# Two-layer transformer with experts: sorted results weighted and scattered by block, with two changed block boundaries

## The chip, the cores and the metric

The program runs on one core of one Trainium2 chip as a single launch. The metric is the device time of one execution in microseconds (us): the median of several executions. The profile is of one execution, and its span runs from the first to the last instruction that the profiler saw.

## The reference

The reference computes two layers over 4 sequences of 512 tokens with 256 features, all in float32. Layer 0 is attention with a feed-forward layer of 16 experts (four per token), layer 1 a gated convolution with a small MLP and a feed-forward layer of two experts, of which each token takes one. What the change touches is the last of these and the end of layer 0's experts:

```
logits = x @ gate_w.T                      # 2 experts
probs  = softmax(logits);  sel = argmax(probs)
top_w  = probs[sel]
h = silu(x @ w_gate[sel].T) * (x @ w_up[sel].T)      # 256 -> 1024
y = h @ w_down[sel].T                                # 1024 -> 256
out = x_before + gb * (top_w * y)
```

## The kernel before, in words

The program is a row of blocks. Within one, each engine (SyncE or SP for loads and stores, GpSimd or POOL, ScalarE or ACT, VectorE or DVE, TensorE or PE) has an instruction list of its own in a fixed order, written out by hand, and semaphores tie the lists together. At a block's end all engines meet in a barrier. `recycle()` (line 110) then clears the semaphores on GpSimd and meets again; it is called behind the routed experts, but not between the last two blocks. GpSimd has a drain ahead of the block-end barrier, one ahead of the clear and one ahead of the barrier behind it.

`routed_experts` (from line 1289) is the end of layer 0: it takes 79 blocks of 128 sorted rows. A row has 256 features, its weight and its destination (`ROW` = 258). `destination` (line 1400) reads weight and destination out of the loaded block, ScalarE scales the result (line 1386), and GpSimd scatters it (line 1354). GpSimd then waits until the scatters have landed, and the block ends. `gated_conv` begins with plain loads of those results (line 1556): four loads of 512 KB for each of the four sequences.

`mlp_and_dispatch` (from line 1864) ends with the sorting of layer 1: for each of the four sequences VectorE works out the weight (`choose`, line 2110) and the slot of each token (line 2118), and GpSimd scatters four tiles of 128 rows to `d_sorted` (line 1979).

`sorted_experts` (from line 2196) takes the 17 blocks of 128 sorted rows (2,048 tokens and up to one block of padding), and each in 4 steps over 256 of the 1,024 hidden columns. `steps` (line 2225) gives each engine's order: at each step of the program it calls the engine's stages with their lags. TensorE transposes a block of rows (line 2360), multiplies it with gate and up weights (lines 2415 to 2417), transposes h (line 2383) and multiplies it with the down weights (lines 2400 to 2403). Every operand is split in a high and a low part: ScalarE copies the high part, VectorE subtracts for the low one. For the down weights that is line 2279 and line 2313, ahead of everything else on these engines. In the trace the split down weights have the name x_w. SP loads the eight pieces of the down weights first (line 2237), through two buffers, then three blocks of rows (line 2242), and then by turns a block of rows and a store of a result (line 2246). Results are stored in sorted order.

At the end GpSimd gathers the result rows back into the order of tokens in 16 indirect loads (line 2271). VectorE multiplies each tile of 128 rows with the tokens' weight and with gb (line 2342), adds two tiles at a time to X (line 2347), and SP stores them (line 2262).

## Time and profile before

| | |
|---|---|
| median of 3 executions | 1209.13 us (1208.3 to 1211.52) |
| the profiled execution | 1206.37 us, its span 1204.6 us |
| TensorE busy | 954.6 us, 79% of the span |
| VectorE, ScalarE, GpSimd busy | 740.9, 651.9, 455.8 us |
| mean granted TensorE clock | 0.886 of full speed |

The profile's page gives each engine's busy time and, in 40 slices of about 30 us, where it is busy. The other views are of the trace: busy time by stretch, the order of time (start, duration, engine, line, operation, in brackets the idle time ahead of it and what ended that), the waits of a queue, and the transfers with the time from issue to landing. A busy share over the whole span says little here, as the stages have different limits.

### The profile page before, as it was taken

The numbers are of one execution on the slowest core, as the hardware profiler recorded it, in microseconds if no ns is written. First come the engines' busy times: TensorE is split into PE (matmuls) and PEld (weight loads), VectorE is DVE, ScalarE is ACT, GpSimd is POOL, SyncE is SP. The second block draws the span as 40 slices with busy tenths as digits, with TensorE's granted clock in tenths as the row PEclk, the third lists the DMA queues.
The fourth block names the chain that finished last, engine by engine and source line by source line (L and its number), as shares of the span: only waits on it lengthen the run. The fifth ranks groups of instructions, "written<-read, shape, count | busy, mean of one in ns | idle before, by whom it ended". The sixth has DMA issues, their size and how long they took to land. (4 is left out here: it accounts for less than half of the span.)

```text
span 1204.6 us, 21432 instructions
## 1 busy us (share of the span) xinstructions
PE 954.6 (79%) x5454; PEld 797.4 (66%) x5454; DVE 740.9 (62%) x1891; ACT 651.9 (54%) x1697; POOL 455.8 (38%) x634
## 2 busy tenths in 40 slices
PE   6681989999988768699999904897899825999980
PEld 2570778888876656589999803676677614888870
DVE  4860889999975755495555428984466633433433
ACT  3652999999972454386666514696343213333330
POOL 3373556666650577124444414755001220000005
PEclk9796899999997778899999956899899957999995
DMA  6066443333404424193444274100413012010004
GB/s 240 26 227 209 107 100 94 91 93 91 93 10 138 148 101 173 56 321 120 123 126 125 97 243 145 70 1 1 136 53 96 23 65 70 27 34 29 28 18 139
DMA packets 112395, 123.10 MB, mean 102 GB/s; under 512 B 46912, under 2 KB 85440, under 8 KB 112184
## 3 DMA queue, kind: packets, MB, share of 16 engines
q1 hardware_dynamic: 102920, 97.98, 27.3%
q0 software_dynamic: 8560, 23.06, 5.3%
q10 hardware_dynamic: 832, 1.05, 0.3%
q8 instruction: 40, 0.66, 0.2%
q14 instruction: 43, 0.35, 0.1%
HBM read 77.72 MB, written 44.32 MB: 101 GB/s over the span
## 5 line engine op out<-in xcount | busy, mean ns | idle before, releaser
L717 ACT ACTIVATE PR<-PS,nmax 128x128 f32<-128x128 f32 (+3 forms) x256 | 135.6, 552 | 9.1 <-DVE nmax L758 8.1
L758 DVE TENSOR_REDUCE nmax<-PS 128x1 f32<-128x128 f32 (+3 forms) x256 | 113.3, 481 | 39.2 <-PE PS L661 33.7
L635 POOL TENSOR_SCALAR PR<-PR,rinv 128x128 f32<-128x128 f32 (+3 forms) x256 | 132.1, 538 | 0.0
L1354 POOL DMA_INDIRECT r_results<-r_y,r_to x79 | 75.9, 961 | 112.1 <-DVE r_to L1409 76.9
L660 PE MATMUL PS<-K,Q 128*128 128x128 f32 (+3 forms) x256 | 83.6, 386 | 29.7 <-PEq L138 25.9
L766 DVE TENSOR_TENSOR PTlo<-PS,PThi 128x512 fp32r<-128x512 f32 (+1 forms) x192 | 103.0, 590 | 2.9 <-ACT PThi L727 2.9
L727 ACT ACTIVATE PThi<-PS 128x512 fp32r<-128x512 f32 (+1 forms) x192 | 96.8, 546 | 4.6 <-PE PS L673 4.6
L2271 POOL DMA_INDIRECT x_yg<-x_results,d_slots x16 | 17.5, 1094 | 196.0 <-DMA x_results<-x_y 191.5
L673 PE MATMUL PS<-ident,PR 128*128 128x128 f32 x640 | 86.0, 280 | 3.6 <-DVE PTlo L766 3.0
L2324 DVE TENSOR_TENSOR x_h<-PS,x_sg 128x256 f32<-128x256 f32 x68 | 28.9, 425 | 92.7 <-ACT x_sg L2293 92.7
L689 PE MATMUL PS<-PThi,V 128*128 128x512 f32 (+3 forms) x256 | 84.5, 343 | 1.2 <-DVE PTlo L766 0.5
L2293 ACT ACTIVATE x_sg<-PS 128x256 f32<-128x256 f32 x68 | 26.2, 385 | 97.9 <-PE PS L2417 97.9
L689 PE MATMUL PS<-PTlo,V 128*128 128x512 f32 (+3 forms) x256 | 75.5, 321 | 0.0
L673 PEld LDWEIGHTS PS<-ident,PR 128*128 128x128 f32 x640 | 68.8, 142 | 9.6 <-DVE PTlo L766 5.5
L949 POOL DMA_INDIRECT r_sorted<-o_hrow,o_slots x64 | 63.8, 997 | 28.7 <-issue 18.1
L1398 DVE TENSOR_TENSOR r_xlo<-PS,r_xhi 128x256 fp32r<-128x256 f32 x79 | 33.4, 423 | 66.1 <-ACT r_xhi L1369 63.9
L660 PEld LDWEIGHTS PS<-K,Q 128*128 128x128 f32 x256 | 51.0, 203 | 32.1 <-issue 29.3
L2415 PE MATMUL PS<-r_wlo,r_xhi 128*128 x158 | 59.8, 378 | 2.1 <-issue 1.8
L1369 ACT ACTIVATE r_xhi<-PS 128x256 fp32r<-128x256 f32 x79 | 30.4, 385 | 56.6 <-PE PS L2417 53.9
L661 PE MATMUL PS<-maskb,identb 128*128 128x128 bf16 x256 | 60.3, 235 | 0.0
L717 ACT ACTIVATION_READ_ACCUMULATOR PR<-PS,nmax 128x1 f32 x256 | 58.6, 229 | 0.0
L2401 PE MATMUL PS<-x_w,x_hhi 128*128 (+1 forms) x136 | 57.2, 438 | 0.1
(369 smaller groups left out, 3070.7 us busy)
## 6 DMA issues: line engine op xcount, KB each, us to landing
r_xg<-r_sorted SPq DMA_DIRECT2D x79, 129.0 KB
r_wst<-in_routed SPq DMA_DIRECT2D x16, 608.0 KB, 5.3
K<-k_parts SPq DMA_DIRECT2D x120, 64.0 KB, 1.8
v_parts<-vp SPq DMA_DIRECT2D x4, 1024.0 KB, 7.2
V<-v_parts SPq DMA_DIRECT2D x64, 64.0 KB, 2.1
mlp_st<-r_results SPq DMA_DIRECT2D x8, 512.0 KB, 7.9
c_yg<-r_results SPq DMA_DIRECT2D x8, 512.0 KB
mlp_st<-in_up SPq DMA_DIRECT2D x8, 512.0 KB, 3.5
```

Source lines behind the costliest of these rows:

```text
L635: pool.tensor_scalar(PR[:, e % 4, i, 0:w], PR[:, e % 4, i, 0:w], rinv[:, e % 4, i:i + 1], 1.0, ALU.mult, ALU.mult).then_inc(norm_done, 1)
L660: pe.matmul(k.PS[:, i, 0:w], Q4[u][:, s // 2, P * i:P * i + P], K4[u][:, s, 0:w], start=True, stop=False)
L661: pe.matmul(k.PS[:, i, w - P:w], k.identb[:], k.maskb[:], start=False, stop=True).then_inc(s_ready, 1)
L673: ins = pe.transpose(k.PS[:, 4 + bank, at % 512:at % 512 + P], PR[:, (e - TRANS) % 4, i, P * j:P * j + P], k.ident[:])
L689: ins = pe.matmul(O[:, P * j:T], V4[u][:, j, s, :], pt[:, ge % 2, PT_AT[j]:PT_AT[j] + w], start=(s == 0 and j == 0 and part == 0), stop=(s ...
L717: act.activation(PR[:, e % 4, i, 0:w], k.PS[:, i, 0:w], ACT.Exp, bias=nmax[:, e % 4, i:i + 1], accum_out=rsum[:, e % 4, i:i + 1]).then_inc ...
L727: act.activation(PThi[:, e % 2, at:at + w], k.PS[:, 4 + n, 0:w], ACT.Copy).then_inc(hi_done, 1)
L758: dve.tensor_reduce(nmax[:, e % 4, i:i + 1], k.PS[:, i, 0:P * (i + 1)], AX_X, ALU.max, negate=True).then_inc(max_done, 1)
L766: dve.tensor_tensor(PTlo[:, (e - LO) % 2, at:at + w], k.PS[:, 4 + n, 0:w], f32(PThi[:, (e - LO) % 2, at:at + w]), ALU.subtract).then_inc(l ...
L949: pool.indirect_dma_start(out=d.sorted, out_offset=bass.IndirectOffsetOnAxis(ap=slots[:, b * TT + t, choice:choice + 1], axis=0), in_=hrow ...
L1354: pool.indirect_dma_start(out=d.results, out_offset=bass.IndirectOffsetOnAxis(ap=to[:, i % TO_LANES:i % TO_LANES + 1], axis=0), in_=y[:, i ...
L2415: pe.matmul(out, x_hi, w_lo, start=first, stop=False)
```

## The change

- The block of `routed_experts` is opened without GpSimd's drain at its end. The drains around the clearing of the semaphores, in `recycle`, stay.
- A sorted row of layer 1 gets the form that layer 0 has: 258 columns, the last two its weight and its token number; the fill of unused rows carries a number beyond all tokens.
- SP waits for the sorted rows and loads three blocks of them first, then the down weights, in eight loads without waits between them (their staging lies in the tile that takes the results at the end), then the other blocks. ScalarE and VectorE split the down weights in four parts, one in each of the first four steps, and TensorE waits for a part when it needs it.
- VectorE reads weight and destination out of each block (`destination`), ScalarE and VectorE scale the result with it, and GpSimd scatters it to its token's row; padding rows go to spare rows. A load of a block waits also until weight and destination of the block three before have been read.
- At the end SP waits for the scatters and loads four batches of rows, 512 KB each, with plain loads; VectorE multiplies two tiles at a time with gb and adds them.

```diff
-        block = c.enter_context(nc.Block())
+        block = c.enter_context(nc.Block(no_gpsimd_drain=True))
...
-        self.sorted = k.dram("d_sorted", [L1_BLOCKS * P, D])
+        self.sorted = k.dram("d_sorted", [L1_BLOCKS * P, ROW])
...
-        h = k.sb(n("h"), [P, 2, TT, D], F32, c)
+        hrow = k.sb(n("h"), [P, 2, TT, ROW], F32, c)
+        h = hrow[:, :, :, 0:D]
...
+            pool.memset(zero[:, 0:D + 1], 0.0).then_inc(zero_set, 1)
+            pool.memset(zero[:, D + 1:ROW], NOWHERE).then_inc(zero_set, 1)
...
-                                            in_=h[:, b % 2, t, :], in_offset=None).then_inc(d.scattered[b], 16)
+                                            in_=hrow[:, b % 2, t, :], in_offset=None).then_inc(d.scattered[b], 16)
...
-                own.link(dve.tensor_tensor(d.weight[:, cols], mx[:], sm[:], ALU.mult))
+                own.link(dve.tensor_tensor(hrow[:, b % 2, :, D], mx[:], sm[:], ALU.mult))
+                own.link(dve.tensor_copy(hrow[:, b % 2, :, D + 1], d.token[:, cols]))
...
-        results = k.dram("x_results", [N * P, D])
+        results = k.dram("x_results", [B * T + 2 * P, D])
-        w2st, w2 = sb("w2st", [2, 2, D]), sb("w2", [L1_EXPERTS, FC, 2, D], F32R)
+        w2st = yg[:].rearrange("p (c e f) d -> p c e f d", c=C, e=L1_EXPERTS)
...
             def load_down(i):
-                if i >= 2:
-                    sp.wait_ge(w2_done, i - 1)
-                sp.dma_start(w2st[:, i % 2], down_d[i // (FC // 2), :, 2 * (i % (FC // 2)):2 * (i % (FC // 2)) + 2, :]).then_inc(w2_in[i % 2], 16)
+                for e in range(L1_EXPERTS):
+                    sp.dma_start(w2st[:, i, e], down_d[e, :, 2 * i:2 * i + 2, :]).then_inc(w2_in[i], 16)
             def load_block(i):
                 if i >= 3:
                     sp.wait_ge(xT_ready, i - 2)
+                    sp.wait_ge(to_done, 2 * (i - 2))
                 sp.dma_start(xg[:, i % 3, :], d.sorted[i * P:(i + 1) * P, :]).then_inc(x_in[i % 3], 16)
-            def store_block(i):
-                sp.wait_ge(y_done, i + 1)
-                sp.dma_start(results[i * P:(i + 1) * P, :], y[:, i % 2, :]).then_inc(y_out[i % 2], 16)
-            for i in range(PARTS):
-                load_down(i)
-            sp.dma_start(gb[:], row_set(k, 5, slice(1, 2))).then_inc(gb_in, 16)
             for b in range(B):
                 sp.wait_ge(d.scattered[b], 16 * TT)
             for i in range(3):
                 load_block(i)
-            for i in range(N):
-                if i + 3 < N:
-                    load_block(i + 3)
-                store_block(i)
+            for i in range(C):
+                load_down(i)
+            sp.dma_start(gb[:], row_set(k, 5, slice(1, 2))).then_inc(gb_in, 16)
+            for i in range(3, N):
+                load_block(i)
+            for i in range(2):
+                sp.wait_ge(y_out[i], 16 * ((N + 1 - i) // 2))
+            for b in range(B):
+                rows = results[b * T:(b + 1) * T, :].rearrange("(t p) d -> p t d", p=P)
+                sp.dma_start(yg[:, b * TT:(b + 1) * TT, :], rows).then_inc(y_back[b], 16)
...
         def _(pool):
+            pool.iota(spare[:], pattern=[[P, 2]], base=B * T, channel_multiplier=1, allow_small_or_imprecise_dtypes=True).then_inc(spare_set, 1)
+            for i in range(N):
+                pool.wait_ge(to_done, 2 * (i + 1))
+                pool.wait_ge(y_done, i + 1)
+                pool.indirect_dma_start(out=results, out_offset=bass.IndirectOffsetOnAxis(ap=to[:, i % 4:i % 4 + 1], axis=0),
+                                        in_=y[:, i % 2, :], in_offset=None).then_inc(y_out[i % 2], 16)
             for i in range(2):
                 pool.wait_ge(y_out[i], 16 * ((N + 1 - i) // 2))
-            for b in range(B):
-                for t in range(b * TT, (b + 1) * TT):
-                    pool.indirect_dma_start(out=yg[:, t, :], out_offset=None, in_=results,
-                                            in_offset=bass.IndirectOffsetOnAxis(ap=d.slots[:, t:t + 1], axis=0)).then_inc(y_back[b], 16)
...
+            def down_weights(s):
+                if s < C:
+                    act.wait_ge(w2_in[s], 16 * L1_EXPERTS)
+                    act.activation(w2[:, :, 2 * s:2 * s + 2, 0, :], w2st[:, s], ACT.Copy).then_inc(w2_hi, 1)
...
-                    act.activation(yr[:, i % 2, :], k.PS[:, Y[i % 2], D:2 * D], ACT.Copy).then_inc(yr_done, 1)
-            steps((-2, block_hi), (0, silu), (1, split_h), (3, result))
+                    act.wait_ge(to_done, 2 * (i + 1))
+                    act.activation(yr[:, i % 2, :], k.PS[:, Y[i % 2], D:2 * D], ACT.Copy, scale=share[:, i % 4:i % 4 + 1]).then_inc(yr_done, 1)
+            steps((-2, block_hi), (0, silu), (0, down_weights), (1, split_h), (3, result))
...
+            def down_weights(s):
+                if s < C:
+                    dve.wait_ge(w2_hi, s + 1)
+                    f = slice(2 * s, 2 * s + 2)
+                    dve.tensor_tensor(w2[:, :, f, 1, :], w2st[:, s], f32(w2[:, :, f, 0, :]), ALU.subtract).then_inc(w2_done, 1)
...
+            def destination(s):
+                if s % C == 0:
+                    i = s // C
+                    dve.wait_ge(x_in[i % 3], 16 * (i // 3 + 1))
+                    if i == 0:
+                        dve.wait_ge(spare_set, 1)
+                    if i >= 4:
+                        dve.wait_ge(y_done, i - 3)
+                        dve.wait_ge(y_out[i % 2], 16 * (i // 2 - 1))
+                    dve.tensor_copy(share[:, i % 4:i % 4 + 1], xg[:, i % 3, D:D + 1]).then_inc(to_done, 1)
+                    dve.tensor_tensor(to[:, i % 4:i % 4 + 1], xg[:, i % 3, D + 1:ROW], spare[:, i % 2:i % 2 + 1], ALU.min).then_inc(to_done, 1)
...
-                    dve.tensor_tensor(y[:, i % 2, :], k.PS[:, Y[i % 2], 0:D], yr[:, i % 2, :], ALU.add).then_inc(y_done, 1)
-            steps((-2, block_lo), (0, times), (1, split_h), (3, result))
+                    dve.scalar_tensor_tensor(out=y[:, i % 2, :], in0=k.PS[:, Y[i % 2], 0:D], scalar=share[:, i % 4:i % 4 + 1], in1=yr[:, i % 2, :],
+                                             op0=ALU.mult, op1=ALU.add).then_inc(y_done, 1)
+            steps((-2, block_lo), (-1, destination), (0, times), (0, down_weights), (1, split_h), (3, result))
             dve.wait_ge(gb_in, 16)
             for b in range(B):
-                dve.wait_ge(y_back[b], 16 * TT)
-                for t in range(b * TT, (b + 1) * TT):
-                    dve.scalar_tensor_tensor(out=yg[:, t, :], in0=yg[:, t, :], scalar=d.weight[:, t:t + 1], in1=gb[:, b, :],
-                                             op0=ALU.mult, op1=ALU.mult).then_inc(scaled, 1)
+                dve.wait_ge(y_back[b], 16)
                 for g in range(2):
                     tiles = slice(b * TT + 2 * g, b * TT + 2 * g + 2)
-                    dve.wait_ge(scaled, b * TT + 2 * g + 2)
+                    dve.tensor_tensor(yg[:, tiles, :], yg[:, tiles, :], gb[:, b, :].unsqueeze(1).to_broadcast([P, 2, D]), ALU.mult).then_inc(scaled, 1)
+                for g in range(2):
+                    tiles = slice(b * TT + 2 * g, b * TT + 2 * g + 2)
+                    dve.wait_ge(scaled, b * 2 + g + 1)
                     dve.tensor_tensor(k.X[:, tiles, :], k.X[:, tiles, :], yg[:, tiles, :], ALU.add).then_inc(x_done, 1)
...
-                    pe.wait_ge(w2_done, PARTS)
+                    pe.wait_ge(w2_done, s + 1)```

The first place is SP's list at the start of the sorted experts and up to its end; x_w2st is the staging of the down weights, x_xg a block of rows, gb the gates. Before:

```order
L2237 DMA x_w2st<-in_down 128x512 x8
L2249 DMA x_gb<-mod_rows 128x4x256
L2242 DMA x_xg<-d_sorted 128x256 x4
L2246 DMA x_results<-x_y 128x256
L2242 DMA x_xg<-d_sorted 128x256
```

And changed, to the list's end:

```order
L2250 DMA x_xg<-d_sorted 128x258 x3
L2244 DMA x_yg<-in_down 128x512 x8
L2258 DMA x_gb<-mod_rows 128x4x256
L2250 DMA x_xg<-d_sorted 128x258 x14
L2265 DMA x_yg<-x_results 128x4x256 x4
L2270 DMA out<-X 128x2x256 x8
```

Three blocks of rows have moved ahead of the eight pieces of down weights, the stores of results are gone from this list, and four loads of results stand ahead of the output's stores.

The second place is VectorE's list in the first steps of the sorted experts, with x_xlo and x_hlo the low parts of the rows and of h. Before, from the first split of the down weights:

```order
L2313 TENSOR_TENSOR x_w<-x_w2st,x_w 128x2x256 x8
L2319 TENSOR_TENSOR x_xlo<-PS,x_xhi 128x256
L2324 TENSOR_TENSOR x_h<-PS,x_sg 128x256 x2
L2328 TENSOR_TENSOR x_hlo<-PS,x_hhi 128x256
L2319 TENSOR_TENSOR x_xlo<-PS,x_xhi 128x256
L2324 TENSOR_TENSOR x_h<-PS,x_sg 128x256
L2328 TENSOR_TENSOR x_hlo<-PS,x_hhi 128x256
```

And changed, from the same low part of the first block:

```order
L2332 TENSOR_TENSOR x_xlo<-PS,x_xhi 128x256
L2344 COPY x_share<-x_xg 128x1
L2345 TENSOR_TENSOR x_to<-x_xg,x_spare 128x1
L2350 TENSOR_TENSOR x_h<-PS,x_sg 128x256
L2326 TENSOR_TENSOR x_w<-x_yg,x_w 128x2x2x256
L2350 TENSOR_TENSOR x_h<-PS,x_sg 128x256
L2326 TENSOR_TENSOR x_w<-x_yg,x_w 128x2x2x256
L2354 TENSOR_TENSOR x_hlo<-PS,x_hhi 128x256
```

The splits of the down weights stand between h and its low part now, in pieces twice as large; ScalarE's list has the same form, with the copies of the high parts.

The third place is GpSimd's list from its last scatter of sorted rows on. Before:

```order
L1979 DMA d_sorted<-m_h,d_slots 2176x256 x4
L1871 UNCONDITIONAL_BRANCH
L2265 UNCONDITIONAL_BRANCH
L2271 DMA x_yg<-x_results,d_slots 128x256 x16
```

And changed:

```order
L1983 DMA d_sorted<-m_h,d_slots 2176x258 x4
L1873 UNCONDITIONAL_BRANCH
L2273 UNCONDITIONAL_BRANCH
L2275 IOTA x_spare 128x2
L2279 DMA x_results<-x_y,x_to 2304x256 x17
```

Sixteen gathers at the end have become seventeen scatters, one behind each block's result.

## Rows read from the trace of the kernel before

**Rows 1.** Busy time by stretch: stretch, length, busy us (count) of each engine, clock, DMA share, GB/s.

```profile
980.00:990.00 10.00, 0.00 (x0) 0.00 (x0) 0.91 (x2) 1.26 (x2) 2.38 (x3) 0.50 0.28 95
...
1010.00:1100.00 90.00, 90.00 (x472) 74.35 (x471) 35.17 (x93) 30.91 (x94) 0.00 (x0) 0.99 0.08 24
...
1180.00:1190.00 10.00, 0.00 (x0) 0.00 (x0) 5.54 (x12) 0.00 (x0) 7.87 (x8) 0.50 0.50 154
```

**Rows 2.** Order of time, end of the routed experts and start of the gated convolution.

```profile
691.55 0.96 POOL L1354 DMA_INDIRECT r_results<-r_y,r_to  x1 [0.30 <-issue]
701.39 2.04 SPq L1556 DMA_DIRECT2D mlp_st<-r_results  x4
```

**Rows 3.** Transfers from 690 to 694 us in 40 equal slices, GB/s of each.

```profile
GB/s 0 0 0 0 0 287 328 410 246 41 0 0 0 0 0 0 0 0 410 369 369 164 0 0 0 0 0 0 0 0 205 369 369 328 41 0 0 0 0 0
```

**Rows 4.** Waits of SP's queue, 692 to 712 us: us in total, times, longest.

```profile
SPq L1297 <- PEq L1297: 25.1, 1, 25.1
SPq L113 <- PEq L113: 0.5, 1, 0.5
```

**Rows 5.** Order of time, start of the sorted experts.

```profile
982.02 0.96 POOL L1979 DMA_INDIRECT d_sorted<-m_h,d_slots  x1 [0.30 <-issue]
985.35 15.07 SPq L2237 DMA_DIRECT2D x_w2st<-in_down  x8
988.43 1.30 ACT L2279 ACTIVATE x_w<-x_w2st 128x512 fp32r<-128x512 f32 x2 [11.78 <-DMA x_w2st<-in_down]
...
1006.44 0.69 PE L2360 MATMUL PS<-ident,x_xg 128*128 128x128 f32 x2 [28.89 <-DMA x_xg<-d_sorted]
...
1008.15 0.79 PE L2415 MATMUL PS<-u_lo,x_xhi 128*128 x1 [1.02 <-DVE x_xlo L2319]
```

**Rows 6.** Order of time, from the last result to the last sum.

```profile
1172.04 0.42 DVE L2336 TENSOR_TENSOR x_y<-PS,x_yr 128x256 f32<-128x256 f32 x1 [1.47 <-ACT x_yr L2305]
1174.43 0.99 POOL L2271 DMA_INDIRECT x_yg<-x_results,d_slots  x1 [191.45 <-DMA x_results<-x_y]
...
1199.03 1.67 DVE L2342 SCALAR_TENSOR_TENSOR x_yg<-x_yg,d_weight,x_gb 128x256 f32<-128x256 f32 x4 [2.74 <-DMA x_yg<-x_results,d_slots]
1200.62 1.28 DVE L2347 TENSOR_TENSOR X<-X,x_yg 128x512 f32<-128x512 f32 x2
```

**Rows 7.** Waits of SP's queue, 489 to 530 us, at the routed experts' start.

```profile
SPq L113 <- PEq L113: 1.2, 1, 1.2
```

**Rows 8.** Order of time, start of the routed experts.

```profile
504.90 4.20 SPq L1335 DMA_DIRECT2D r_xg<-r_sorted  x4
...
507.91 1.40 PE L1431 MATMUL PS<-ident,r_xg 128*128 128x128 f32 x4 [6.20 <-DMA r_xg<-r_sorted]
```

**Rows 9.** Order of time, single operations on 128x1024 tiles.

```profile
448.70 1.05 ACT L1000 ACTIVATE o_hrow<-o_h 128x1024 f32<-128x1024 f32 x1
...
715.26 1.22 DVE L1712 TENSOR_TENSOR mlp_st<-mlp_st,c_gb 128x1024 f32<-128x1024 f32 x1
```

**Rows 10.** Order of time, three results near the end of the routed experts.

```profile
686.50 0.47 ACT L1386 ACTIVATE r_y<-PS,r_share 128x256 f32<-128x256 f32 x1 [0.33 <-PE PS L2417]
...
687.73 0.96 POOL L1354 DMA_INDIRECT r_results<-r_y,r_to  x1 [1.24 <-ACT r_y L1386]
...
690.23 0.47 ACT L1386 ACTIVATE r_y<-PS,r_share 128x256 f32<-128x256 f32 x1 [0.89 <-DMA r_results<-r_y,r_to]
```

**Rows 11.** Order of time, second step of the sorted experts.

```profile
1012.68 0.39 ACT L2293 ACTIVATE x_sg<-PS 128x256 f32<-128x256 f32 x1 [1.18 <-PE PS L2417]
...
1013.44 0.41 DVE L2328 TENSOR_TENSOR x_hlo<-PS,x_hhi 128x256 fp32r<-128x256 f32 x1
...
1014.31 0.38 PE L2383 MATMUL PS<-ident,x_h 128*128 128x128 f32 x2
```

**Rows 12.** Transfers: the load issued at 701.39, and all eight; KB, median us to landing.

```profile
mlp_st<-r_results SPq DMA_DIRECT2D x1, 512.0 KB, 4.4
...
mlp_st<-r_results SPq DMA_DIRECT2D x8, 512.0 KB, 7.9
```

More of the change, by code:

```diff
@@ L1842, in __init__ @@
         sb = lambda name, shape, dt=F32: k.sb("d_" + name, [P] + shape, dt, c)
-        self.sorted = k.dram("d_sorted", [L1_BLOCKS * P, D])
-        self.slots_f, self.slots, self.weight = sb("slots_f", [NT]), sb("slots", [NT], I32), sb("weight", [NT])
+        self.sorted = k.dram("d_sorted", [L1_BLOCKS * P, ROW])
+        self.slots_f, self.slots = sb("slots_f", [NT]), sb("slots", [NT], I32)
         self.token, self.back, self.first = sb("token", [NT]), sb("back", [NT]), sb("first", [L1_BLOCKS])
@@ L1883, in mlp_and_dispatch @@
         var, rs = k.sb(n("var"), [P, TT], F32, c), k.sb(n("rs"), [P, TT], F32, c)
-        h = k.sb(n("h"), [P, 2, TT, D], F32, c)
-        zero = h[:, 1, TT - 1, :]
+        hrow = k.sb(n("h"), [P, 2, TT, ROW], F32, c)
+        h = hrow[:, :, :, 0:D]
+        zero = hrow[:, 1, TT - 1, :]
         lg, ex = k.sb(n("lg"), [P, TT, E], F32, c), k.sb(n("ex"), [P, TT, E], F32, c)
@@ L1946, in _ @@
             load_rows(1)
-            sp.wait_ge(zero_set, 1)
+            sp.wait_ge(zero_set, 2)
             sp.dma_start(d.sorted.rearrange("(n p) e -> p n e", p=P),
-                         zero.unsqueeze(1).to_broadcast([P, L1_BLOCKS, D])).then_inc(zeroed, 16)
+                         zero.unsqueeze(1).to_broadcast([P, L1_BLOCKS, ROW])).then_inc(zeroed, 16)
             sp.wait_ge(wlo_done, MLP_T)
@@ L1960, in _ @@
         def _(pool):
-            pool.memset(zero, 0.0).then_inc(zero_set, 1)
+            pool.memset(zero[:, 0:D + 1], 0.0).then_inc(zero_set, 1)
+            pool.memset(zero[:, D + 1:ROW], NOWHERE).then_inc(zero_set, 1)
             pool.memset(d.zeros[:], 0.0).then_inc(filled, 1)
@@ L2212, in sorted_experts @@
         yg, gb = sb("yg", [NT, D]), sb("gb", [B, D])
+        spare, share, to, spare_set, to_done = sb("spare", [2]), sb("share", [4]), sb("to", [4], I32), k.sem("x_spare_set"), k.sem("x_to_done")
+        w2st = yg[:].rearrange("p (c e f) d -> p c e f d", c=C, e=L1_EXPERTS)
         gb_in = k.sem("x_gb_in")
         S = lambda s: k.sem("x_" + s)
-        w2_in, w2_hi, w2_done = [S(f"w2_in{i}") for i in range(2)], S("w2_hi"), S("w2_done")
+        w2_in, w2_hi, w2_done = [S(f"w2_in{i}") for i in range(C)], S("w2_hi"), S("w2_done")
         x_in, xT_ready, xhi_done, xlo_done = [S(f"x_in{i}") for i in range(3)], S("xT_ready"), S("xhi_done"), S("xlo_done")
@@ L2222, in sorted_experts @@
         UP, XT, HT, Y = (0, 1, 2), 3, (4, 5), (6, 7)
-        PARTS = L1_EXPERTS * FC // 2
         def steps(*stages):
@@ L2389, in down @@
                 if i == 0:
-                    pe.wait_ge(w2_done, PARTS)
+                    pe.wait_ge(w2_done, s + 1)
                 pe.wait_ge(hlo_done, s + 1)
```

11 lines of the change are left out of this document (2 added, 9 removed).

## The prediction

> **What bounds the kernel now.** I read the table of busy time by stretch first, then the order of time in the stretches where TensorE stands still, then the queues' waits there. The sorted-expert loop needs no help: from 1,010 to 1,100 us TensorE is busy for 90.00 of 90.00 us at a granted clock of 0.99, with VectorE at 35 and ScalarE at 31 [rows 1]. From 980 to 990 us and from 1,180 to 1,190 us TensorE is busy for nothing [rows 1]. The reader is to see three dead stretches, and each part of the change touches one:
>
> 1. Routed experts' end. The last scatter is issued at 691.55 and SP's next load at 701.39 [rows 2]. The last bytes of a scatter move about 693.4 us: the view covers 690 to 694 us in 40 slices, and its last non-zero one is the 35th [rows 3]. SP waits 25.1 us for the block-end barrier, but only 0.5 us for the barrier after the semaphores are cleared [rows 4]. So about 7 us pass between the landing and the first barrier, where GpSimd has nothing left but its drain.
> 2. Start of the sorted experts. The last scatter is issued at 982.02, SP's first down-weight load at 985.35, ScalarE's first split is at 988.43; TensorE's first transpose, which waits for a block of rows, comes only at 1006.44 and its first product at 1008.15 [rows 5]. All eight down-weight pieces go ahead of the rows, two buffers at a time.
> 3. The end. The last result is ready at 1172.04 + 0.42 = 1172.46 (call it t0), GpSimd begins sixteen gathers at 1174.43, the last four weightings start at 1199.03, and the last sums end at 1200.62 + 1.28 = 1201.90 [rows 6]. The span ends at 1204.6, so t0 to the end is 32.1 us.
>
> **Part 1, the drain.** The block's end loses one GpSimd drain, but the recycling behind it still has two, in front of and behind the clear, and all engines wait for the second barrier. In the trace of before, that second barrier costs 0.5 us with two drains in it [rows 4], and 1.2 us at the earlier boundary with three [rows 7]. A drain is thus cheap once one has been paid. I read the 7 us as work that the first drain after 79 scatters finds, whichever that is, and count 0. The bounds are 0 and 701.39 - 693.4 less two barriers of 0.5 = 7.0 us gained; a loss has nothing to come from, as no instruction is added but the same barrier.
> The Trainium skill (VectorE: DVE Perf Modes, section The DRAIN you can't avoid) puts the boilerplate drains of all engines at about 12 ns each. By that the removal is worth nothing, as in my sum, though for another reason; the trace agrees at the earlier boundary and not at this one, where only the drain stands in the gap.
>
> **Part 2, the start.** SP now issues three row blocks first, so the block load leaves at about 985.4 in place of the first down-weight load. Its price: at the start of the routed experts a 129 KB block of rows of the same width was issued at 504.90 and let TensorE go at 507.91, 3.0 us [rows 8]. That is nearest, and I take it; the bounds are 2.5 us (a scatter of 128 KB [rows 10]) and 4.4 us (a load of 512 KB [rows 12]). TensorE's transpose then starts at 988.4, not 1006.44: 18.0 us gained. The 1.7 us from transpose to first product stay.
> What hid nothing before is now inside the first four steps: four splits of 128x1024 on ScalarE and four on VectorE, which wait for their pieces. A ScalarE copy of that size takes 1.05 us and a VectorE operation 1.22 us [rows 9]. The first down-weight load landed 988.43 - 985.35 = 3.1 us after issue [rows 5], so the first pair lands near 991; all eight are 2 MB, as much as four loads of 512 KB, whose median is 7.9 us [rows 12], so the last lands near 996. The second silu comes 1012.68 - 1008.15 = 4.5 us after the first product [rows 5, 11], so the second split is asked for near 995 and the fourth 5 us later: the loads are in time. The splits are not free. In the step where the first transposed h is split, the second silu starts at 1012.68, VectorE's residue of h at 1013.44 and TensorE's next transposes, which wait for that residue, at 1014.31 [rows 11]. With the weights between them the chain is 0.39 silu + 1.05 + 1.22 + 0.41, so the residue ends at 1012.68 + 3.07 = 1015.8 instead of 1013.85, and TensorE stands for 1.5 us. The same work recurs in the next two steps, but it adds up to 1.8 us on ScalarE and 2.1 to 2.8 us on VectorE against a step of (1172 - 1008) / 17 / 4 = 2.4 us, so the lateness hardly grows. I take 1.7 us lost, bounds 0 and 3.4. Net of part 2: 18.0 - 1.7 = **16.3 us**.
>
> **The loop itself: nothing.** SP no longer stores; GpSimd scatters each result and was idle. Behind GpSimd's waits stands only the next scatter; VectorE waits for y's slot two blocks later. In the routed block a result ends at 686.50 + 0.47, its scatter starts at 687.73 (0.76 us later), and the scatter issued then frees its slot at 690.23, 2.5 us later [rows 10]. That is 3.3 us against two blocks of 9.6 us. Two one-column operations on VectorE per block, a scale on ScalarE's copy and another form of the final sum lie under TensorE's 90 of 90 us; without that cover they would cost under 1 us a block. SP's load of a block now also waits for that block's slot to have given up its weight and destination, one step later than the transpose it waited for already, and two blocks ahead of need. The wider rows, the second memset and the copy of the token numbers come before the path or add one small VectorE operation to it: 0.1 us.
>
> **Part 3, the end.** New chain from t0: 0.1 (ScalarE's scaled copy takes 0.47 us in the routed block; the plain one a little less), 0.76 until the scatter, 2.5 until it has landed: t0 + 3.4. SP then issues four plain loads of 512 KB; four such took 2.04 us to issue [rows 2]. The same kind of load, first after an idle queue, landed 4.4 us after issue; over all eight the median is 7.9 [rows 12]. So batch 0 is there at t0 + 7.8 and batch 3 near t0 + 3.4 + 1.5 + 7.9 = t0 + 12.8. VectorE does 16 operations of 128x512 at 1.28 / 2 = 0.64 us [rows 6]: 10.3 us from t0 + 7.8 on, and batch 3's are not held by its load. Last sum at t0 + 18.1. From last sum to the span's end were 1204.6 - 1201.9 = 2.7 us: t0 + 20.8. Gain 32.1 - 20.8 = **11.3 us**. Bounds: first load at 3 us, 12.7 gained; first load at the median 7.9, 7.8 gained.
>
> **Sum.** 0 + 16.3 - 0.1 + 11.3 = 27.5 us. The profiled execution took 1206.4 us, so 1178.9; the median of the runs shown, 1209.1, lies 2.8 us above it, and I forecast medians: 1209.1 - 27.5 = **1181.6 us**. With the bounds of parts 2 and 3 taken as independent it is about 1179 to 1186.
>
> **Rivals.**
> - *The drain's 7 us do vanish* (0.13): the later drains are another kind, or the work is done meanwhile. For it: the second barrier's 0.5 us. Against: all engines still wait for two GpSimd drains. Up to 7.0 us more: 1174.6.
> - *The first steps stay at the low clock* (0.09). Over 980 to 990 us the granted clock is 0.50 [rows 1], 1.2 GHz, and TensorE starts there in both kernels. Before, it then ran without a pause. Now it stands in the first steps, and if the clock stays low through the four, each takes up to 4.8 instead of 2.4 us: 9.6 us less what the cold first product costs already, and I take 8 us more: 1189.6. Against: the pauses are 1.5 us, once.
> - *Slower: the scatter's turn holds VectorE* (0.03). VectorE runs in order; its final sum waits for the slot of two blocks before, and TensorE follows. A turn T beyond 19.2 us costs (T - 19.2) / 2 for each of 15 blocks; from T = 22.9 it eats all of the gain, and at 24 us the time is 1217.6. Measured T is 3.3, so only scatters seven times slower here than in the routed block would do it.
> - *The rows cannot start earlier* (0.03): something else, such as the up weights, holds the first product until about 1006. Then only the end pays: 1209.1 - 11.2 = 1197.9. Against: in the rows of before TensorE waits for the rows' load alone.
>
> **Numbers.** The forecast keeps 0.72. Range 1174 to 1189: it takes in the bounds, the drain's case and nearly all of the clock's. A measurement of this kernel tells about 0.3% (3.6 us) from no change. Faster by more than that: forecast, drain, clock, late rows, 0.96 after a little for what I overlook; slower 0.03; the same 0.01.
>
> **What the profile of the changed kernel shows if this is right.** The gap between the routed experts' last scatter and the next load is still near 9.8 us, with SP's long wait moved from the first barrier to the second. TensorE's first transpose of the sorted block comes about 6 us after the last scatter's issue, not 24; it stands once for 1 to 2 us in the first steps; the loop is full at 9.6 us a block. After the last result: one scatter, four loads, VectorE without pauses of more than 1 us for 10 us, and the end 21 us after t0. Wrong would be a gap of 3 us after the routed block, VectorE waiting in the loop for a scatter, or VectorE idle between the batches at the end.

## The result, and the profile after

The changed kernel takes 1173.77 us (median of 8 runs, 1169.13 to 1177.56), the kernel before 1209.89 us (8 runs, 1208.3 to 1213.56): a ratio of 0.9701, 95% interval 0.9678 to 0.9723. It is 36.1 us faster; forecast were 27.5. The median lies 0.2 us under the low end of the range.

The profiled execution of after has a span of 1175.5 us against 1204.6. The two spans differ by 29.1 us, and the order of time says where (all in us; a stage ends where the next begins):

| stage | before | after | change |
|---|---|---|---|
| start to the routed experts' last scatter | 691.55 | 696.98 | +5.4 |
| that scatter to SP's next load | 9.84 | 3.31 | -6.5 |
| to the last scatter of the sorting | 280.63 | 279.98 | -0.7 |
| that scatter to the first product of the sorted experts | 26.13 | 7.74 | -18.4 |
| first product to the last result | 164.31 | 167.87 | +3.6 |
| last result (t0) to the end of the span | 32.14 | 19.62 | -12.5 |

The first line is no effect of the change, which touches nothing there: that stretch ended between 692.6 and 698.7 us in the profiled executions of the fifteen experiments below. Without it the stages give 34.5 us, which lies inside the interval of the ratio (33.5 to 39.0 us). The surprise is the second line: the prediction had counted it at nothing.

The routed experts' end, after, in the order of time; before it was 691.55 and 701.39 [rows 2]:

```profile
696.98 0.96 POOL L1355 DMA_INDIRECT r_results<-r_y,r_to  x1 [0.30 <-issue]
...
700.29 2.04 SPq L1557 DMA_DIRECT2D mlp_st<-r_results  x4
```

The waits of SP's queue there, after; before they were 25.1 and 0.5 [rows 4]:

```profile
SPq L1297 <- PEq L1297: 18.5, 1, 18.5
SPq L113 <- PEq L113: 0.5, 1, 0.5
```

The wait for the block's end (L1297) became 6.6 us shorter, and the wait for the second barrier (L113) stayed 0.5: the two drains of the recycling did not take over what the removed one had cost.

The start of the sorted experts, after, in the order of time [rows 5]:

```profile
980.27 0.96 POOL L1983 DMA_INDIRECT d_sorted<-m_h,d_slots  x1 [0.30 <-issue]
...
984.24 1.27 SPq L2250 DMA_DIRECT2D x_xg<-d_sorted  x3
985.55 3.75 SPq L2244 DMA_DIRECT2D x_yg<-in_down  x8
...
986.30 0.69 PE L2387 MATMUL PS<-ident,x_xg 128*128 128x128 f32 x2 [10.58 <-DMA x_xg<-d_sorted]
...
988.01 0.79 PE L2442 MATMUL PS<-u_lo,x_xhi 128*128 x1 [1.02 <-DVE x_xlo L2332]
```

The rows are there 2.1 us after their load's issue (3.0 were forecast), the first transpose comes 6.0 us after the last scatter, and the down weights' loads (into x_yg, their staging) are issued behind the rows.

Then TensorE's first steps. Busy time by stretch of after (columns as in rows 1: TensorE, its weight loads, VectorE, ScalarE, GpSimd; the last three are the granted clock, the share of DMA time and GB/s):

```profile
987.90:993.00 5.10, 4.99 (x12) 3.98 (x13) 1.18 (x4) 2.14 (x3) 0.00 (x0) 0.50 0.86 284
993.00:998.00 5.00, 3.86 (x21) 3.03 (x20) 4.20 (x7) 3.44 (x7) 0.00 (x0) 0.99 0.65 235
998.00:1003.00 5.00, 4.47 (x23) 3.40 (x23) 3.27 (x9) 2.26 (x5) 0.00 (x0) 1.00 0.10 26
1012.00:1100.00 88.00, 88.00 (x466) 72.58 (x465) 36.53 (x111) 31.40 (x94) 8.65 (x9) 1.00 0.09 28
```

The same view of before, its first 5 us:

```profile
1008.00:1013.00 5.00, 4.85 (x17) 3.93 (x18) 0.44 (x2) 1.56 (x4) 0.00 (x0) 0.67 0.11 26
```

And TensorE's two longer pauses in these steps, after, in the order of time:

```profile
996.57 0.47 PE L2428 MATMUL PS<-x_w,x_hhi 128*128 x1 [1.14 <-DVE x_hlo L2354]
...
1002.10 0.48 PE L2428 MATMUL PS<-x_w,x_hhi 128*128 x1 [0.53 <-DVE x_hlo L2354]
```

TensorE stands for 1.14 and 0.53 us, both times for h's residue: 1.7 us in sum, as forecast, though in two pauses where one was drawn. New is the clock: it is at 0.50 (1.2 GHz) for the first 5 us, where before it was at 0.67 on average, and 12 matrix products are done in place of 17. From 1,012 us on TensorE is busy for 88.00 of 88.00 us with the scatters beside it.

The end, after, in the order of time [rows 6]:

```profile
1155.40 0.48 DVE L2362 SCALAR_TENSOR_TENSOR x_y<-PS,x_share,x_yr 128x256 f32<-128x256 f32 x1 [1.57 <-ACT x_yr L2317]
1156.64 0.96 POOL L2279 DMA_INDIRECT x_results<-x_y,x_to  x1 [4.05 <-DVE x_y L2362]
1159.03 2.02 SPq L2265 DMA_DIRECT2D x_yg<-x_results  x4
1163.03 1.29 DVE L2370 TENSOR_TENSOR x_yg<-x_yg,x_gb 128x512 f32<-128x512 f32 x2 [7.15 <-DMA x_yg<-x_results]
...
1171.46 1.28 DVE L2374 TENSOR_TENSOR X<-X,x_yg 128x512 f32<-128x512 f32 x2
```

From t0 = 1155.88: 0.76 to the scatter, 2.4 to the loads, 4.0 to the first batch, then VectorE's 16 operations without a pause in 9.7 us, and 2.8 us for the stores.

### The profile page after: what moved, and what is told of

It is laid out like the page before. It is cut to its first block and busy times, and to the rows that moved or that the text cites. A ratio compares the mean times of both kernels' runs of the same rounds, so it can differ in the third digit from the quotient of the medians.

```text
span 1175.5 us, 21496 instructions
## 1 busy us (share of the span) xinstructions
PE 958.9 (82%) x5454; PEld 799.0 (68%) x5454; DVE 742.1 (63%) x1917; ACT 652.2 (55%) x1693; POOL 455.1 (39%) x637
## 3 DMA queue, kind: packets, MB, share of 16 engines
q10 hardware_dynamic: 832, 1.05, 0.3%
## 5 line engine op out<-in xcount | busy, mean ns | idle before, releaser
L1355 POOL DMA_INDIRECT r_results<-r_y,r_to x79 | 75.9, 961 | 112.5 <-DVE r_to L1410 77.3
L2350 DVE TENSOR_TENSOR x_h<-PS,x_sg 128x256 f32<-128x256 f32 x68 | 28.9, 424 | 86.7 <-ACT x_sg L2304 86.7
L2279 POOL DMA_INDIRECT x_results<-x_y,x_to x17 | 16.3, 962 | 157.0 <-DVE x_to L2345 144.6
L2442 PE MATMUL PS<-r_wlo,r_xhi 128*128 x158 | 59.2, 375 | 2.5 <-issue 1.8
L2428 PE MATMUL PS<-x_w,x_hhi 128*128 (+1 forms) x136 | 57.2, 437 | 1.8 <-DVE x_hlo L2354 1.7
## 6 DMA issues: line engine op xcount, KB each, us to landing
mlp_st<-r_results SPq DMA_DIRECT2D x8, 512.0 KB, 7.9
c_yg<-r_results SPq DMA_DIRECT2D x8, 512.0 KB
mlp_st<-in_up SPq DMA_DIRECT2D x8, 512.0 KB, 3.6
```

Of the source, the lines that this page charges most:

```text
L1355: pool.indirect_dma_start(out=d.results, out_offset=bass.IndirectOffsetOnAxis(ap=to[:, i % TO_LANES:i % TO_LANES + 1], axis=0), in_=y[:, i ...
L2428: last = pe.matmul(k.PS[:, Yb, :], hhi[:, s % 3, f * P:(f + 1) * P], moving(w2f, e, cols), start=first, stop=end)
L2442: pe.matmul(out, x_hi, w_lo, start=first, stop=False)
```

## The experiments

Below, "the gap" is the time from the routed experts' last scatter to SP's next load, 9.84 us before and 3.31 after. Medians of one kernel differ by up to 0.3% from one set of runs to the next, so the stages are read from the traces, and the ratio (to the kernel before in the same set) stands beside them.

### The drain: is it the removed one, and what is its price made of?

**The drain taken from the kernel before, and put back into the changed one.** In `routed_experts`:

```diff
-        block = c.enter_context(nc.Block())
+        block = c.enter_context(nc.Block(no_gpsimd_drain=True))
```

> The kernel before with the one change that the routed block's end has no GpSimd drain; all else as before. If the drain is what the 7 us before the first barrier were (the theory now), the gap from the routed experts' last scatter to SP's next load falls from 9.84 to about 3.3 us and the time by 6.5 us, to about 1203 (a ratio of 0.9946). If the 6.5 us that the changed kernel shows there came with another part of the change (the wider rows, other memory), the gap stays at 9.8 and the time at 1209.

Measured: 1204.86 us, ratio 0.9932 (0.9911 to 0.9953). The order of time:

```profile
695.26 0.96 POOL L1354 DMA_INDIRECT r_results<-r_y,r_to  x1 [0.30 <-issue]
...
698.57 2.04 SPq L1556 DMA_DIRECT2D mlp_st<-r_results  x4
```

> The changed kernel with the GpSimd drain put back at the routed block's end. Drain theory: the gap is 9.8 us again and the time 6.5 us above the changed kernel's, near 1180.3, and that is where the prediction without the drain's gain stood (1181.6). Rival (the drain's time is regained elsewhere): the gap is 9.8 but the time stays within 2 us of 1173.8.

Measured, with the same line undone in the changed kernel: 1180.7 us, ratio 0.9746 (0.9702 to 0.9791).

```profile
694.01 0.96 POOL L1355 DMA_INDIRECT r_results<-r_y,r_to  x1 [0.30 <-issue]
...
703.86 2.22 SPq L1557 DMA_DIRECT2D mlp_st<-r_results  x4
```

Gaps of 3.31 and 9.85 us: the one drain alone makes 6.5 us, in either kernel. Nothing else of the change is needed for it.

**One more drain in the loop.** The changed kernel with the drain at the end, and in GpSimd's loop:

```diff
+                if i == 59:
+                    pool.drain()
```

> As the run before, with one more GpSimd drain behind the 60th of the 79 scatters, in the loop, where scatters have slack. Count theory (a drain costs in proportion to the scatters issued since the last drain, 6.5 / 79 = 0.08 us each): the drain in the loop takes 5 us unseen, the one at the end has 19 scatters and takes 1.6 us, so the gap is 3.3 + 1.6 = 4.9 us and the time about 1175.4. Rival (a fixed price of a drain that follows a scatter): the gap stays at 9.8 and the time at 1180.3.

Measured: 1175.87 us, ratio 0.9699 (0.966 to 0.9739). The two scatters on either side of the new drain, the last scatter, and SP's load:

```profile
655.81 0.96 POOL L1355 DMA_INDIRECT r_results<-r_y,r_to  x1 [1.28 <-DVE r_to L1412]
662.54 0.96 POOL L1355 DMA_INDIRECT r_results<-r_y,r_to  x1 [5.76 <-DVE r_to L1412]
...
695.29 0.96 POOL L1355 DMA_INDIRECT r_results<-r_y,r_to  x1 [0.31 <-issue]
...
700.25 2.04 SPq L1559 DMA_DIRECT2D mlp_st<-r_results  x4
```

The gap is 4.96 us; the count theory had said 4.9. GpSimd stands 5.76 us behind the 60th scatter (the label names VectorE, which had long been done: a drain has no row, and its time goes to the wait beside it). So 79 scatters cost 6.53 us, 0.083 each, and 19 cost 1.65, 0.087 each. A fixed price is out.

**A plain drain behind the first barrier**, in the changed kernel:

```diff
         routed.close()
+        nc.gpsimd.drain()
         k.recycle()
```

> The changed kernel with a plain GpSimd drain put behind the block's first barrier, ahead of the clear of the semaphores; nothing else comes back. The prediction's own theory (whichever drain comes first behind the scatters pays) has the two later drains of the recycling pay already, so one more changes nothing, and neither does it if only a drain ahead of the first barrier costs: gap 3.3, time 1173.8. Rival (kind: a plain drain pays for the scatters wherever it stands, and the recycling's drains are of a kind that does not): the 6.5 us are back, as a wait of about 7 us for the second barrier; gap 9.8, time about 1180.

Measured: 1182.18 us, ratio 0.9761 (0.9715 to 0.9808). Scatter and load, and the waits of SP's queue:

```profile
694.42 0.96 POOL L1355 DMA_INDIRECT r_results<-r_y,r_to  x1 [0.30 <-issue]
...
704.26 2.04 SPq L1557 DMA_DIRECT2D mlp_st<-r_results  x4
```

```profile
SPq L1297 <- PEq L1297: 18.5, 1, 18.5
SPq L113 <- PEq L113: 7.0, 1, 7.0
```

The price is back, gap 9.84, and has moved from the first barrier to the second. This is the picture that the prediction drew for the change itself. What it had wrong is that the recycling's own drains would pay. They stand behind this spot, and in the changed kernel, where no drain comes ahead of them, the whole wait for the second barrier is 0.5 us.

**Does it go away by itself?** The convolution's block, which comes next, ends without a GpSimd drain, too (the same edit there):

> The changed kernel, and the convolution's block, the one after the routed experts, ends without a GpSimd drain, too. The next plain drain is then the one at the end of the block ahead of the sorted experts, 290 us later, with 79 + 16 scatters behind it. Debt theory (a drain pays for every scatter since the last plain drain, however long ago; today the convolution's end pays it where others are waited for): the gap from the last scatter of that block to SP's first load of rows grows from 3.97 by 79 x 0.083 = 6.5 to about 10.5 us, and the time by 6.5 to about 1180. Rival (what a drain waits for is done by itself within that time): gap 3.6 to 4.0, time unchanged.

Measured: 1176.76 us, ratio 0.9714 (0.9668 to 0.9761).

```profile
980.80 0.96 POOL L1983 DMA_INDIRECT d_sorted<-m_h,d_slots  x1 [0.30 <-issue]
...
984.44 1.27 SPq L2250 DMA_DIRECT2D x_xg<-d_sorted  x3
```

3.64 us, in place of 3.97 in the changed kernel: nothing is carried along. Two runs have a drain nearer to the scatters: a plain drain in the convolution's block between GpSimd's wait for the first rows and its first operation there, and one behind its fifth, the residue of the output weights (`pool.drain()` in `pair` and in `root`):

> The changed kernel with a plain GpSimd drain in the convolution's block, after the wait for the first rows and ahead of GpSimd's first operation there, which starts 12.4 us after the last scatter's issue. If what a drain pays for is done by itself with time, the operation still starts 12.4 to 13 us after it. If only a plain drain pays, it starts 6.5 us later, near 18.9 us. In between (a part is done by then) would give the pace.

```profile
692.57 0.96 POOL L1355 DMA_INDIRECT r_results<-r_y,r_to  x1 [0.30 <-issue]
705.06 3.29 POOL L1576 TENSOR_TENSOR mlp_st<-mlp_st 128x1024 f32<-128x1024 f32 x1 [11.53 <-DMA mlp_st<-r_results]
```

> The changed kernel with a plain GpSimd drain in the convolution's block behind the output weights' residue, where GpSimd's next operation follows at once, 41.9 us after the last scatter's issue in the changed kernel. Done by itself with time or by the four operations between: the next operation starts within 0.5 us of its place, and 2.4 us after the residue's start. Only a plain drain pays: it starts 6.5 us later, 9 us after the residue's start.

```profile
733.05 2.34 POOL L1582 TENSOR_TENSOR c_wo_lo<-c_yf,c_wo_hi 128x1024 fp32r<-128x1024 f32 x1 [4.78 <-ACT c_wo_hi L1641]
735.55 1.01 POOL L1579 TENSOR_TENSOR c_rs<-c_var,mhalf 128x4 f32<-128x4 f32 x1 [0.16 <-DVE c_var L1721]
```

The next operation starts 12.49 us behind the scatter, and 2.5 us behind the residue; without the drains it was 12.4 and 2.4. Both drains are free (1171.65 and 1172.34 us, one run each). That fits time, and it fits the recycling, which lies ahead of all three. The last run tells these apart. In the changed kernel with the drain at the block's end, GpSimd does this ahead of it:

```diff
+            for i in range(20):
+                pool.memset(y[:], 0.0).then_inc(zeroed, 1)
+                pool.wait_ge(zeroed, 3 + i)
```

> The changed kernel with the drain back at the routed block's end, and 20 memsets of the result tile (128x768, one after the other, results unused) on GpSimd between the last scatter's landing and the drain. If what the drain pays for is done by itself with time or by other instructions, SP's next load comes 1.4 us after the last memset, as it comes 1.4 us after the landing where there is no drain. If only a drain or the clear of the semaphores ends it, the load comes 1.4 + 6.5 = 7.9 us after the last memset. In between gives the pace at which it is done by itself.

```profile
696.93 0.96 POOL L1355 DMA_INDIRECT r_results<-r_y,r_to  x1 [0.30 <-issue]
699.38 15.86 POOL L1360 MEMSET r_y<- 128x768 f32 x20 [1.49 <-DMA r_results<-r_y,r_to]
...
722.71 2.04 SPq L1560 DMA_DIRECT2D mlp_st<-r_results  x4
```

Measured: 1197.52 us (one run). The memsets end at 699.38 + 15.86 = 715.24, and the load comes 7.5 us later. They begin 2.45 us after the last scatter's issue, when it has landed, so without a drain a load comes 3.31 - 2.45 = 0.9 us after the landing, not the 1.4 that the expectation took; 0.9 + 6.5 = 7.4. The whole price is still there after 16 us and 20 other instructions. Time does not pay it; a plain drain does, and behind the recycling it is gone for nothing.

### The second boundary

**The block ahead of the sorted experts without a GpSimd drain** (the same edit):

> The changed kernel, and the block ahead of the sorted experts, too, ends without a GpSimd drain (16 scatters lie behind it). Count theory, with 6.5 / 79 us for each scatter: the drain there takes 1.3 us, the gap from the last scatter to SP's first load of rows falls from 3.97 to about 2.7 us (not lower: that load waits for the scatters' landing, some 2.5 us after the issue), and the time by 1.2 us. Rival (the drain is nothing here, as the landing is what is waited for): gap 3.97, time unchanged.

Measured: 1176.23 us, ratio 0.9704 (0.9674 to 0.9735).

```profile
982.20 0.96 POOL L1983 DMA_INDIRECT d_sorted<-m_h,d_slots  x1 [0.30 <-issue]
...
985.21 1.27 SPq L2250 DMA_DIRECT2D x_xg<-d_sorted  x3
```

3.01 us, against 3.56 to 3.97 in thirteen traces of kernels with the drain there: 0.6 to 1.0 us won, a little less than the 1.2 expected. If these scatters land after 2.45 us like the routed ones (e15), the load now comes 985.21 - 982.20 - 2.45 = 0.6 us after the landing, so the landing would be what binds; no run shows that by itself. The medians can't tell the gain.

### The first steps

**The weights' splits behind the split of h** (ScalarE; VectorE's list likewise):

```diff
-            steps((-2, block_hi), (0, silu), (0, down_weights), (1, split_h), (3, result))
+            steps((-2, block_hi), (0, silu), (1, split_h), (0, down_weights), (3, result))
```

> The changed kernel with each step's split of the down weights put behind the split of h in ScalarE's and VectorE's order, in place of ahead of it. My theory, that TensorE's pauses of 1.14, 0.53 and 0.18 us in the first steps are the weights' splits in the way of the silu and of h's residue: the pause for the residue goes, but TensorE's product down waits for the weights' residue itself, so about 1 us of 1.85 is won, bounds 0 and 1.9. Rival (the pauses are the load of the weights or the clock): they stay at 1.85 us in sum, and so does the time.

Measured: 1174.14 us, ratio 0.9686 (0.9646 to 0.9725). TensorE's only wait in the first 16 us, and the stretch where the first pause was:

```profile
PE PS L2442 <- DVE x_xlo L2332: 1.0, 1, 1.0
```

```profile
992.60:995.60 3.00, 3.00 (x17) 2.47 (x16) 2.53 (x6) 2.67 (x5) 0.00 (x0) 1.00 0.70 246
```

The pauses are gone (the one wait left is the one ahead of the first product), and first product to last result takes 165.72 us, 2.15 less than in the changed kernel, somewhat more than the bound of 1.9; the clock also rose sooner, 4.7 us after the first product in place of 5.1. The pauses were the place of the splits in the order.

**TensorE warmed**: 40 transposes of the identity behind its last work ahead of the sorted experts, 16 at their start.

```diff
+            for i in range(40):
+                pe.transpose(k.PS[:, 0, 0:P], k.ident[:], k.ident[:])
```

> The changed kernel with 40 transposes of the identity on TensorE behind its last work ahead of the sorted experts, and 16 more at the start of the sorted block, all into banks that are free, results unused. Theory (the first 5 us of the products run at 0.50 of the clock because TensorE stood still before them, which cost 1.7 us more than before): the granted clock at the first product is 1.00, or the rise comes 2 to 4 us sooner, and the first steps take 1 to 2.5 us less. Rival (the clock's rise is bound to the products' own start): clock 0.50 for the same 5 us, time unchanged.

Measured: 1173.26 us, ratio 0.9702 (0.9656 to 0.9747). Busy time by stretch, from the first product at 982.89 on, and the new one among TensorE's waits:

```profile
982.89:985.90 3.01, 3.01 (x13) 2.47 (x14) 0.42 (x1) 1.46 (x3) 0.00 (x0) 1.00 0.86 280
```

```profile
PE PS L2412 <- DVE x_h L2352: 0.5, 1, 0.5
```

The clock is 1.00 from the first product on, and the stretch to the last result takes 166.27 us, 1.60 less, although a new pause of 0.5 us for the silu's product comes in beside the old ones (1.7 us). So the low clock cost the changed kernel some 2.1 us, an estimate from 1.6 and 0.5; the kernel before paid a part of that, too.

**The order of the loads**, down weights ahead of the rows again, all else as changed:

```diff
-            for i in range(3):
-                load_block(i)
             for i in range(C):
                 load_down(i)
+            for i in range(3):
+                load_block(i)
```

> The changed kernel with the four pairs of down-weight loads issued ahead of the first three row blocks, as in the order of before, but with all eight pieces still in buffers of their own and split inside the steps. Theory (the gain at the start is the order of the loads as well as the spreading of the weights): the rows are issued 4 us later and land behind 2 MB, so the first product comes 8 us later (bounds 4 and 10), while the pauses of 1.85 us in the first steps go: 6 us slower than the changed kernel, near 1180. Rival (the spreading alone is the gain, the order is nothing): the first product within 2 us of its place and the time unchanged.

Measured: 1180.41 us, ratio 0.9751 (0.9709 to 0.9794).

```profile
975.23 0.96 POOL L1983 DMA_INDIRECT d_sorted<-m_h,d_slots  x1 [0.30 <-issue]
...
991.75 0.79 PE L2442 MATMUL PS<-u_lo,x_xhi 128*128 x1 [1.02 <-DVE x_xlo L2332]
```

16.52 us from scatter to first product, 8.8 more than in the changed kernel (expected 8). So of the 18.4 us the order of the loads makes 8.8, and the 9.6 left come with the eight loads without waits and the splits inside the steps, which no run takes apart. The pauses stayed, 1.6 us in sum, against the expectation: with the weights there early, their splits still stand in the way. That agrees with the run before last.

### The end

**The gate's multiplications left out:**

> The changed kernel with the last eight multiplications by the layer's gate left out (the output lacks that factor), so VectorE has 8 operations at the end, not 16. If VectorE sets the end, as the prediction has it (16 at 0.61 us from the first batch's landing on): the end comes up to 4.9 us sooner, until the loads bind; the prediction's loads have the last batch at 12.8 us after the last result, so the last sum would end near 14.1 and the kernel near 16.8 us after it, 2.8 us sooner than 19.6. Rival (the loads or the stores set it): the end stays at 19 to 20 us after the last result.

Measured: 1172.99 us (one run).

```profile
1152.99 0.48 DVE L2362 SCALAR_TENSOR_TENSOR x_y<-PS,x_share,x_yr 128x256 f32<-128x256 f32 x1 [1.57 <-ACT x_yr L2317]
1160.64 2.58 DVE L2370 TENSOR_TENSOR X<-X,x_yg 128x512 f32<-128x512 f32 x4 [7.16 <-DMA x_yg<-x_results]
1164.06 2.61 DVE L2370 TENSOR_TENSOR X<-X,x_yg 128x512 f32<-128x512 f32 x4 [0.83 <-DMA x_yg<-x_results]
```

From t0 = 1153.47 the sums end at 13.2 us (16.9 with the gate), the span of 1171.3 us at 17.8. VectorE does set the end, and gives 1.8 us before loads and stores bind (2.8 expected): now it waits 0.83 us for the third batch, and the stores end 4.6 us behind the last sum in place of 2.8.

**Sixteen gathers in place of the four loads**, with row numbers that a GpSimd iota writes (`own_row`):

```diff
-                sp.dma_start(yg[:, b * TT:(b + 1) * TT, :], rows).then_inc(y_back[b], 16)
...
+                    pool.indirect_dma_start(out=yg[:, t, :], out_offset=None, in_=results[0:B * T, :],
+                                            in_offset=bass.IndirectOffsetOnAxis(ap=own_row[:, t:t + 1], axis=0)).then_inc(y_back[b], 16)
```

> The changed kernel, whose end fetches the token rows by sixteen indirect gathers of GpSimd (row numbers written out ahead) in place of the four plain loads; weighting and scattering in the loop stay. Theory (the end's gain is the gathers' time): from t0, 3.3 us to the scatter's landing, 24.6 us from the first gather to the last rows as in the kernel before, four operations of 0.61 us and 2.8 us for the stores: the end at t0 + 33 in place of 19.6, 13 us slower, near 1187. Rival (the end's gain came from VectorE's lighter work): the end stays at t0 + 20 to 24.

Measured: 1187.71 us, ratio 0.9799 (0.9755 to 0.9842).

```profile
1154.20 0.48 DVE L2367 SCALAR_TENSOR_TENSOR x_y<-PS,x_share,x_yr 128x256 f32<-128x256 f32 x1 [1.57 <-ACT x_yr L2322]
...
1158.09 1.00 POOL L2286 DMA_INDIRECT x_yg<-x_results,x_own_row  x1 [1.68 <-DMA x_results<-x_y,x_to]
...
1182.48 1.29 DVE L2379 TENSOR_TENSOR X<-X,x_yg 128x512 f32<-128x512 f32 x2
```

The span of 1186.5 us ends at t0 + 31.8, where the kernel before ended at t0 + 32.1. The gathers, which GpSimd issues one by one at 1.3 us, are nearly all of the end's gain. VectorE's lighter work gave 0.4 us by itself: from the last rows to the last sum 2.5 us (1181.27 to 1183.77) in place of 2.9. The 1.4 us by which the first gather starts later, behind the scatter, came back because these gathers took 23.2 us from the first issue to the last rows and not 24.6.

### Three edits together

No drain at the second boundary, the splits' new place, and the warm TensorE:

> The changed kernel with three edits of runs before: no GpSimd drain at the block's end ahead of the sorted experts, the weights' splits behind the split of h, and TensorE warmed by transposes of the identity. By the traces they were worth 0.9, 2.1 and 1.6 us alone; if they add up, the stretch from the last scatter to the last result falls by 4.6 us and the time to about 1169.2. Rival (at the full clock the weights' load or their splits bind instead): the pauses come back and only 2 to 3 us are won, 1171.

Measured: 1170.47 us (6 runs, 1168.56 to 1173.58), ratio 0.9668 (0.9636 to 0.9701).

```profile
977.04 0.96 POOL L1983 DMA_INDIRECT d_sorted<-m_h,d_slots  x1 [0.30 <-issue]
...
983.55 0.50 PE L2446 MATMUL PS<-u_lo,x_xhi 128*128 x1 [1.02 <-DVE x_xlo L2334]
...
1148.56 0.48 DVE L2364 SCALAR_TENSOR_TENSOR x_y<-PS,x_share,x_yr 128x256 f32<-128x256 f32 x1 [1.57 <-ACT x_yr L2319]
```

From the last scatter to the last result it takes 172.00 us, 3.6 less than the changed kernel's 175.61, between the two expectations: TensorE waits 0.8 us for the silu's products. The median is 3.3 us lower than the changed kernel's, but the two intervals overlap, so that it beats the changed kernel is read from the traces and not shown by the times. Against the kernel before it is 3.3% faster.

## Why the prediction was wrong, point by point

**The step that failed is part 1**: "I read the 7 us as work that the first drain after 79 scatters finds, whichever that is, and count 0". Half of the sentence holds. The 7 us are work that a drain finds, and it grows with the scatters, 0.083 us for each. "Whichever that is" does not hold. The recycling's drains come next and pay nothing, while a plain drain put ahead of them pays in full (e4), and the block's own drain does so even 16 us later (e15). The prediction read the 0.5 us of the second barrier as a sign that the first drain had paid already; it would have been 0.5 in any case. The trace of the kernel before can't tell these two readings apart. The runs show it: 6.5 us, in place of 0. This was the first rival, with a chance of 0.13 and 7.0 us.

**The rule that was weighed there.** The Trainium skill (VectorE: DVE Perf Modes, section The DRAIN you can't avoid) has the boilerplate drains of all engines at about 12 ns. The Trainium skill says this of the drains of a kernel's preamble and postamble. The drain taken out here is at a block's end, so that its removal is worth nothing did not follow from it. GpSimd's drain behind indirect scatters took 1.65 us behind 19 and 6.5 behind 79. For the recycling's drains the traces show less than 0.5 us together at this boundary, and no more than the 1.2 us wait at the earlier one; neither row shows 12 ns, so the prediction's "the trace agrees at the earlier boundary" was too strong.

**Part 2, the start**, was right in its size: 18.4 us against 18.0. Two errors in it nearly cancel: the rows landed in 2.1 us and not 3.0, but their load left 4.0 us after the scatter's issue and not 3.3. The pauses are right in size, 1.7 us, and so is their cause (e6). **The clock** is the second miss. It was a rival with 8 us more, and came in a mild form: low for 5 us and not through four steps. The loop lost 3.6 us, where the sum had 1.8 for pauses and small edits. Of the other 1.8 us the clock makes about 1.0, an estimate: by the shares of 0.67 and 0.50 it was low for some 3.3 us before and 5.2 us after, 1.9 us longer at half speed. The last 0.8 us were not taken apart. What the warmed TensorE gave back (1.6 us, in spite of a new pause) is more, as it also saves the low clock that the kernel before had.

**The loop's scatters** cost nothing, as forecast: TensorE is busy for 88.00 of 88.00 us with them. The rivals of a scatter's turn that holds VectorE and of rows that can't start earlier did not come.

**Part 3, the end**, was right in its mechanism, VectorE behind the first batch (e8), and 1.2 us too small: the end came 12.5 us earlier in place of 11.3. The first batch landed after 4.0 us, not 4.4, and VectorE's operations took 0.61 us each, not 0.64.

So parts 2 and 3 and the loop gave 18.4 - 3.6 + 12.5 = 27.3 us, where 27.5 had been summed, in part by errors that cancel. The 6.5 us of the drain came on top. With these 6.5 us alone the forecast would have been 1175.1, inside the range. The range reached down to the drain's case (1174.6) and little beyond, and the median fell just below; what is left to it, 1.3 us, is less than the interval of the difference (33.5 to 39.0 us) can tell.

## What to carry to other kernels

A GpSimd drain behind indirect scatters is not free here: count the scatters since the last drain or recycling, at 0.08 us each, and look whether other engines wait at that barrier. The block here had waited for its scatters itself and had the recycling behind it, and did without. When a barrier takes longer than the work ahead of it explains, don't assume that the next one would take the rest over: move or double the suspect and see. And when work that ran ahead of a loop is spread over its first steps, its place in each engine's order is worth a look (2.1 us here), as is the clock that TensorE starts with.

## What the runs showed of the hardware that was not expected

- A plain GpSimd drain costs about 0.083 us for each indirect scatter of 128 rows since the last drain (79: 6.53 us; 19: 1.65 us), though the scatters have landed. Neither 16 us nor 20 memsets make it less (e15). Behind the recycling it is free (e13, e14). Which part of the recycling does that, the drain ahead of the clear, the clear itself or the drain behind it, was not tried, and what the work is stays open.
- An indirect scatter's row shows 0.96 us, but GpSimd's wait for its landing ends 2.45 us after its start (e15). The Trainium skill (Perfetto Trace Analysis, section DMA Instruction — SWDGE (GPSIMD)) says that the profile ends such an instruction with its descriptors and not with the data; the trace agrees in so far as the row ends 1.5 us ahead of that wait.
- 56 transposes whose results nobody reads took TensorE's granted clock from 0.50 to 1.00 at the first product (e7); it rose while the first 40 of them ran.
